# A four-layer graph network on one core: counting edges between message products, and finding inverse degrees inside layer 0

## What was changed

In words: (1) PE counts three groups behind each of 22 tiles of layer 0's messages, and the remaining 32 groups after them. (2) The second pass over the groups is gone. Inverse degrees are split into three bf16 parts, written to DRAM and read back as rows of a table (`inv_rows`: a type and a part on each partition, copied for each of four columns). ACT makes 0/1 rows of the edges' types early on, which go to DRAM and come back as `typ_rows`, into the place of the weights of layers 2 and 3; those are loaded after layer 0's last select. (3) In layer 0, DVE builds a `selector` for each tile; one PE product per group (`select`) puts, for each edge of four columns, the row of inverse degrees of its type in PSUM, one group ahead; DVE's `find` then makes S and, by the running sum, the edge's inverse degree, which later layers use as before. (4) In layer 0, DVE's norm comes after a tile's last find, and a tile's messages two tiles after it on PE. (5) A tile's first column is rounded down to a multiple of four. (6) Buffers are placed anew.

```diff
+LATE, FEW = 3, 3
...
-TB_COLS = 29
+TB_COLS = 32
...
SP:
-            for l in range(L):
+            for l in range(L // 2):
...
+            sp.wait_ge(s["nat_hot"], R)
+            for r in range(R):
+                for a, b in ((0, even), (even, NG)):
+                    sp.dma_start(hot_rows[r]...[a:b], nat_hot[a:b, r, :]...).then_inc(s["hot_saved"], 16)
+            sp.wait_ge(s["hot_saved"], 16 * 2 * R)
+            sp.wait_ge(s["typ_zero"], 1)
+            for q in range(J):
+                for part in range(3):
+                    sp.dma_start(typ_rows[...], hot_rows[:, q, :]).then_inc(s["ld_typ"], 16)
...
+            convert(0)
+            sp.wait_ge(s["t_sel"], total)
+            for l in range(L // 2, L):
+                for k in range(KH):
+                    sp.dma_start(wts[:, l, k, 0:R * D]..., weights[l, :, k * P:(k + 1) * P, :]...).then_inc(s["ld_w2"], 16)
+                    sp.dma_start(wts[:, l, k, R * D:NB], roots[l, k * P:(k + 1) * P, :]).then_inc(s["ld_w2"], 16)
+            with sp.Fori(1, L) as l:
+                convert(entry(sp, l + T_LC, 0, L * NT * CYC))
POOL:
+            pool.memset(typ_rows_f, 0.0).then_inc(s["typ_zero"], 1)
+            pool.memset(inv_rows[:], 0.0).then_inc(s["inv_zero"], 1)
PE:
             for t in range(NT):
                 if t + 1 < NT:
                     turn(t + 1, t + 1)
                 node_products(t, t, 0, t - 1 if t > 1 else None)
+                if t >= LATE:
+                    for g in range(counted, counted + FEW):
+                        count(g)
+                    counted += FEW
+            for g in range(counted, NG):
+                count(g)
+            pe.wait_ge(s["ld_typ"], 16 * 3 * J)
...
+            def select(t, c, v):
+                pe.wait_ge(s["sel_ready"], t + 1)
+                pe.wait_ge(s["S_ready"], v + 1)
+                pe.sem_inc(s["passed"], 1)
+                nc.tensor.matmul(rowb[:], typ_rows[:, bass.ds(c * ROW, P)], inv_sel[:, t % 2, :, :].rearrange("p j n -> p (j n)"),
+                                 start=True, stop=True).then_inc(s["t_sel"], J)
...
+            def messages(t):
+                e = t + NT
+                turn(e, t)
+                node_products(e, t, 1, e if t == 0 else e - 1)
...
+                for t in range(NT):
+                    lo_t, last_t, w_t = visits
+                    if t > 0:
+                        pe.wait_ge(s["y_ready"], t + (NT - 1))
+                    root_product(0, t)
+                    select(t, lo_t + J, w_t + lo_t + J)
+                    four(t, lo_t, t % 2, w_t + lo_t, gb_t + lo_t)
+                    with pe.Fori(lo_t + J, last_t, J) as c:
+                        select(t, c + J, w_t + c + J)
+                        four(t, c, 1 - t % 2, w_t + c, gb_t + c)
+                    if t + 1 < NT:
+                        visits = tile_visits(pe, t + 1)
+                        select(t + 1, visits[0], visits[2] + visits[0])
+                    four(t, last_t, t % 2, w_t + last_t, gb_t + last_t)
...
+                    if t > 1:
+                        messages(t - 2)
+                messages(NT - 2)
+                messages(NT - 1)
...
+            pe.wait_ge(s["ld_w2"], 16 * (L // 2) * KH * 2)
ACT:
+                if e == 0:
+                    act.wait_ge(s["hot_saved"], 16 * 2 * R)
...
-            act.wait_ge(s["tab_ready"], 1)
+            act.wait_ge(s["made"], 1)
...
+            for r in range(R):
+                nc.scalar.activation(nat_off[:, r % 2, :], nat_typ, ACT.Abs, scale=-1.0, bias=iota[0:NG, r:r + 1])...
+                nc.scalar.activation(nat_hot[:, r, :], nat_off[:, r % 2, :], ACT.Relu, scale=-1.0, bias=ones[0:NG, 0:1])...
...
+            for i in range(3):
+                act.wait_ge(s["inv_split"], i + 1)
+                act.dma_start(inv_tab[i].rearrange("r (h n) -> h r n", n=HS), inv_parts[:, i, :, :]).then_inc(s["inv_saved"], 16)
+            act.wait_ge(s["inv_saved"], 16 * 3)
+            for q in range(J):
+                act.dma_start(inv_rows[q * ROW:q * ROW + 3 * R, :], inv_tab.rearrange("i r n -> (i r) n")).then_inc(s["inv_rows"], 16)
...
+            for t in range(NT):
+                elu_exp(t)
+                if t > 0:
+                    rows_out(0, t - 1)
+            rows_out(0, NT - 1)
DVE:
+            col(v.tensor_scalar(coli[:, 0:1], c(19), 0.0, None, ALU.add))
+            col(v.tensor_scalar(coli[:, 1:2], coli[:, 0:1], J.bit_length() - 1, None, ALU.logical_shift_right))
+            col(v.tensor_scalar(c(19), coli[:, 1:2], float(J), None, ALU.mult))
...
+            def selector(t):
+                v.tensor_tensor(inv_sel[:, t % 2, :, :], inv_rows[:, t * P:(t + 1) * P]..., quarter[:]..., ALU.mult).then_inc(s["sel_ready"], 1)
+
+            def find(t, c, w, at, back):
+                for j in range(J):
+                    if back:
+                        dve.wait_ge(s["agg_mm"], w + (j + 1 + BIAS - back * J))
+                    if j == 0:
+                        dve.wait_ge(s["inv_add"], w + 1)
+                        dve.wait_ge(s["t_sel"], w + J)
+                        dve.sem_inc(s["passed"], 1)
+                    v.scalar_tensor_tensor(out=S[:, at * J + j, :], in0=iota[:, t * P:(t + 1) * P], scalar=dst_c[:, bass.ds(c + j, 1)],
+                                           in1=rowb[:, j * P:(j + 1) * P], op0=ALU.is_equal, op1=ALU.mult,
+                                           accum_out=found[:, bass.ds(w % (2 * J) + j, 1)]).then_inc(s["S_ready"], 1)
+                dve.wait_ge(s["S_ready"], w + (J + 1))
+                dve.wait_ge(s["inv_add"], w + (J + 1))
+                dve.sem_inc(s["passed"], 1)
+                v.tensor_tensor(inv_c[:, bass.ds(c, J)], inv_c[:, bass.ds(c, J)], found[...], ALU.add).then_inc(s["inv_add"], J)
...
+            selector(0)
+            for t in range(NT):
+                lo_t, last_t, w_t = tile_visits(dve, t)
+                find(t, lo_t, w_t + lo_t, t % 2, 2)
+                with dve.Fori(lo_t + J, last_t, J) as c:
+                    find(t, c, w_t + c, 1 - t % 2, 1)
+                if t + 1 < NT:
+                    selector(t + 1)
+                find(t, last_t, w_t + last_t, t % 2, 0)
+                if t > 0:
+                    layer_norm_elu(0, t - 1, tile_end(t - 1), features(t - 1))
+            layer_norm_elu(0, NT - 1, tile_end(NT - 1), features(NT - 1))
```

More of the change, by code:

```diff
@@ L484, in _ @@
                 node_products(t, t, 0, t - 1 if t > 1 else None)
-            pe.wait_ge(s["y_ready"], NT)
-            nc.tensor.matmul(cnt_ps, zeros[:, 0:NH], zeros[:, 0:P], start=True, stop=True)
-            with pe.Fori(0, NG // 2) as two:
-                for half in range(2):
-                    g = two * 2 + half
-                    pe.wait_ge(s["hot_ready"], g + 1)
-                    for j in range(J):
-                        m = nc.tensor.matmul(cnt_ps, hot_s[:, half, j, :], hot_n[:, half, j, :],
-                                             start=False, stop=True, skip_group_check=True)
-                    m.then_inc(s["cnt_mm"], 1)
@@ L639, in _ @@
             act.dma_start(x1_rows, X[:].rearrange("p t d -> p (t d)")).then_inc(s["x1_saved"], 16)
-            with act.Fori(0, NG // 2) as two:
-                for half in range(2):
-                    g = two * 2 + half
-                    act.wait_ge(s["hot_tr"], g + 3)
-                    act.wait_ge(s["inv_mm"], g + 1)
-                    nc.scalar.activation(hot_t[:, half, :], (rowb, tr)[half][:].bitcast(BF16)[0:NH, 0:GE], ACT.Copy).then_inc(s["hot_t_ready"], 1)
+            act.wait_ge(s["inv_zero"], 1)
+            for i in range(3):
[4 more added lines that the diff above has]
+                act.dma_start(inv_rows[q * ROW:q * ROW + 3 * R, :], inv_tab.rearrange("i r n -> (i r) n")).then_inc(s["inv_rows"], 16)
             def elu_exp(el):
@@ L976, in _ @@
                     hot(hot_n[:, half, :, :], g, 1, P).then_inc(s["hot_ready"], 1)
+            v.memset(inv_c, 0.0)
+            v.tensor_reduce(quarter[:], ident[:].rearrange("p (q k) -> p q k", q=J), AX.X, ALU.add).then_inc(s["made_quarter"], 1)
             dve.wait_ge(s["cnt_mm"], NG + 2)
[L978 removed]
+            v.tensor_scalar(cntm, cnt_ps, 1.0, None, ALU.max).then_inc(s["cnt_max"], 1)
             dve.wait_ge(s["cnt_max"], 1)
[L980 removed]
@@ L999, in _ @@
-            span_hot(0, 0)
-            span_hot(1, 1)
-            with dve.Fori(0, NG // 2 - 1) as two:
-                for half in range(2):
-                    g = two * 2 + half
-                    span_hot(g + 2, half)
-                    find(g, half)
-            find(NG - 2, 0)
-            find(NG - 1, 1)
-            dve.wait_ge(s["inv_found"], NG + 2)
-            dve.wait_ge(s["ld_par"], 48)
+            v.reciprocal(invd, cntm).then_inc(s["inv_ready"], 1)
+            dve.wait_ge(s["inv_ready"], 1)
@@ new lines, in find @@
+            def find(t, c, w, at, back):
+                for j in range(J):
+                    if back:
```

(3 more changed lines are left out.)

235 lines of the change are left out of this document (128 added, 107 removed).

## What the kernel has to compute

```python
def _rgcn_layer(X, W, root, bias, gamma, beta, src, dst, etype, inv_deg):
    h = jnp.einsum('ni,rio->rno', X, W)
    msg = h[etype, src] * inv_deg[:, None]
    agg = jax.ops.segment_sum(msg, dst, num_segments=X.shape[0])
    out = agg + X @ root + bias
    ...
    return jax.nn.elu(layernorm(out) * gamma + beta) + X
...
cnt = cnt.at[dst, edge_type].add(1.0)
inv_deg = 1.0 / jnp.maximum(cnt[dst, edge_type], 1.0)
for l in range(4):
    X = _rgcn_layer(X, ...)
```

## The kernel as it stood

| | us |
|---|---|
| median of 3 runs (lowest, highest) | 2628.98 (2628.79, 2634.01) |
| the profiled execution | 2628.71 |
| its span | 2626.9 |
| PE busy in it | 2162.1 (82%) |
| POOL busy | 1544.4 (59%) |
| DVE busy | 1449.0 (55%) |
| ACT busy | 276.9 (11%) |

### One profiled run, no edit

How to read it: one execution, slowest core, us unless ns; L and a number is a source line. 1 busy time by engine, 2 the same in 40 slices (tenths; PEclk the granted TensorE clock), 3 DMA queues, 4 the chain that set the end, 5 groups by cost and what they waited for, 6 DMA issues and landing times.

```text
span 2626.9 us, 43114 instructions
## 1 busy us (share of the span) xinstructions
PE 2162.1 (82%) x7317; PEld 1284.5 (49%) x7320; DVE 1449.0 (55%) x4907; ACT 276.9 (11%) x538; POOL 1544.4 (59%) x1630
## 2 busy tenths in 40 slices
PE   4489667788888898888888989888889798887775
PEld 2254456664445554344455553445555444445554
DVE  6560999973445664234455652344556423456677
ACT  1114003310001111000011110000111100000000
POOL 3200600037777773777777737777777377777773
PEclk8589559996789998567889995678999956667778
DMA  5013300013444443334444433344444433334342
GB/s 165 0 41 144 130 8 0 0 42 106 120 129 138 145 149 96 105 105 121 129 136 146 145 104 104 106 120 129 138 145 147 140 110 104 105 104 121 105 121 64
DMA packets 103215, 280.43 MB, mean 107 GB/s; under 512 B 27676, under 2 KB 39050, under 8 KB 102798
## 3 DMA queue, kind: packets, MB, share of 16 engines
q0 software_dynamic: 75264, 205.62, 27.5%
q10 hardware_dynamic: 18224, 62.59, 6.2%
q1 hardware_dynamic: 9566, 10.42, 1.3%
HBM read 219.61 MB, written 58.91 MB: 106 GB/s over the span
## 4 chain that ended last, share of the span: by engine, by line
PE 50%; issue 13%; POOL 12%; DVE 9%; DMA 9%; DVEq 2%; POOLq 1%; ACT 1%; SPq 0%; ACTq 0%
PE acc L544 27%; POOL ring L335 12%; DMA ring<-h_rows,idx 8%; PE hp L463 8%; PE pw L463 7%; PE acc L533 3%; DVE S L993 3%; PE acc L536 2%; DVE hot_n L966 1%; DVE hot_s L966 1%; POOLq L204 1%; PE tr L452 1%; ACT XT L580 1%; DVEq L993 1%; PE pw L439 1%
## 5 line engine op out<-in xcount | busy, mean ns | idle before, releaser
L335 POOL DMA_INDIRECT ring<-h_rows,idx x1568 | 1506.3, 961 | 988.4 <-issue 715.2
L544 PE MATMUL acc<-ring,S 128*128 x3712 | 1247.8, 475 | 174.1 <-SPq L255 131.1
L1016 DVE TENSOR_SCALAR S<-iota,ecol 128x128 f32<-128x128 f32 x1856 | 611.7, 367 | 857.3 <-PE acc L544 753.8
L544 PEld LDWEIGHTS acc<-ring,S 128*128 128x128 f32 x3712 | 751.9, 224 | 662.0 <-issue 588.5
L463 PE MATMUL hp<-wts,XT 128*128 (+1 forms) x416 | 220.9, 681 | 22.4 <-ACT XT L580 22.4
L463 PE MATMUL pw<-wts,XT 128*128 (+1 forms) x384 | 197.9, 663 | 20.3 <-ACT XT L580 20.3
L533 PE MATMUL acc<-wts,XT 128*128 (+1 forms) x400 | 121.6, 432 | 62.3 <-issue 62.3
L966 DVE TENSOR_TENSOR hot_s<-iota,place 128x400 bf16<-128x400 f32 x196 | 111.5, 569 | 90.6 <-PE acc L494 85.8
L463 PEld LDWEIGHTS hp<-wts,XT 128*128 128x128 f32 x416 | 86.9, 220 | 126.2 <-issue 126.2
L533 PEld LDWEIGHTS acc<-wts,XT 128*128 128x128 f32 x400 | 81.0, 210 | 118.9 <-issue 110.0
L651 ACT ACTIVATE work<-work 128x256 f32<-128x256 f32 x100 | 41.7, 417 | 899.6 <-DVE work L1045 890.3
(11 more groups left out here) (243 smaller groups left out, 1085.6 us busy)
## 6 DMA issues: line engine op xcount, KB each, us to landing
h_rows<-hst ACTq DMA_DIRECT2D x100, 512.0 KB, 3.0
ring<-h_rows,idx POOLq DMA_INDIRECT x1568, 2.8
wts<-weights SPq DMA_DIRECT2D x32, 128.0 KB, 2.8
x_rows<-X ACTq DMA_DIRECT2D x1, 3200.0 KB, 10.0
wts<-x_rows ACTq DMA_DIRECT2D x1, 3200.0 KB, 11.5
X<-x SPq DMA_DIRECT2D x1, 3072.0 KB
out<-X ACTq DMA_DIRECT2D x2, 1024.0 KB
wts<-roots SPq DMA_DIRECT2D x8, 128.0 KB, 3.0
```

The source lines that it names most:

```text
L335: pool.indirect_dma_start(ring[:, k, :], None, h_gather, bass.IndirectOffsetOnAxis(ap=idx[:, g * J + j:g * J + j + 1], axis=0)).then_inc(l ...
L544: nc.tensor.matmul(accs[t % 2][:, 0:D], S[:, at * J + j, :], ring[:, bass.ds((c + j) % SLOTS, 1), :].rearrange("p a d -> p (a d)"), start= ...
L1016: v.tensor_scalar(S[:, at * J + j, :], iota[:, t * P:(t + 1) * P], dst_c[:, bass.ds(c + j, 1)], inv_c[:, bass.ds(c + j, 1)], ALU.is_equal, ...
```

## Timing with the edit

Run time went down by 3.6%.

The changed kernel takes 2535.09 us (median of 4 runs, 2534.79 to 2537.18) against 2628.89 before in the same comparison: a ratio of 0.9639, 95% interval 0.9625 to 0.9653, 93.8 us less. The forecast was 69 less, 2560, and the range held.

The account below looks back on a forecast made before the run. The prediction took POOL's gathers to bound the layers, with none running during the look-ups; -30 counting, -173 look-ups, +127 layer 0, +7 later layers and +0.5 sum to -69, from 2629 to 2560 us, range 2490 to 2620.

Parts of the forecast that it names:

- the look-ups with no gather beside them: Last count to first aggregate product: look-ups replaced by a trip to DRAM, 188 us becoming 15 (12 to 29), -173.
- Counting: Messages and counting stage: three counts behind each of 22 message tiles, 32 after; counting costs 76 instead of 106, -30.
- Costed at nothing: Start of the kernel: eight activations for edge types and two memsets taken as free, ACT and POOL having idle time.
- Layer 0's length: Layer 0, up to layer 1's first gather: 611 us instead of 484, +127.
- the clock loss: Layer 0's late tiles: a tenth of the work at PE's lower clock level, giving 17.0 us per tile.
- The 16.2 at full clock: Layer 0's late tiles: one round over the engines for a tile of three groups takes 16.2 us without clock loss.
- PE ... stands until F + 5.6: Late tile: PE waits for ACT's copy of X until 5.6 us after F, the end of the previous tile's last find.
- ready ... by F + 2.7: Late tile: PE finishes select, last group and transposes 2.7 us after F, the end of the previous tile's last find.
- Gathers did not set the late tiles: Denies the first rival: gathers still set layer 0, the round being hidden; 2441 us, chance 0.18.
- finds don't slow them: Denies the third rival: finds slow layer 0's gathers to 1.65 us each, as the comparisons did; 2591 us, chance 0.12.
- The slower case: Second rival: PE stays at the lower clock through layer 0; 2818 us, chance 0.07.
- Layers 1 to 3: Later layers: two added groups in late tiles cost up to 3.7 us in layers 1 and 2, less in the last; +7.

Follow-up runs that it names:

- few0: The changed kernel with no count behind the messages, all 98 behind the last one; ratio 0.9747 to the kernel before, 28 us more than the changed kernel.
- zero_act: The changed kernel with POOL's two zeroings of the table rows moved to ACT; ratio 0.9624 to the kernel before, 4 us less than the changed kernel.
- pe_bounds: The changed kernel with PE's loads of the next tile's bounds moved ahead of its group loop; ratio 0.9798 to the kernel before, 42 us more than the changed kernel.
- round_only: The kernel before with only each tile's first column rounded down to a multiple of four; ratio 1.0036 to it, 9 us more.
- late_all: The changed kernel with ACT's X copy first, PE's and DVE's bounds loaded earlier, root and bias behind the first group; ratio 0.9532 to the kernel before.
- split: The changed kernel with the first of a tile's three counts between the halves of its message products; ratio 0.9562 to the kernel before, 2512.9 us.

## Looking back

### Why the prediction was right

**Bounds and sum.** The step from which the gain came, the look-ups with no gather beside them, was right in place and size: 188 us became 17, forecast 15. Two of the other terms were close (-24 for -30, +9 for +7), the second of them by luck (see layers 1 to 3).

**Counting.** Each tile of messages took 5.78, forecast 5.51, with PE standing 1.25 for the third count as worked out. The first gather came at 323.4, forecast 312. (Two sums slip by 3 us: 22 x 1.85 gives 41, of which 38 is carried to that gather, and 357 + 186 is 543, not 546. Neither matters here.) Behind the sum is another limit than it says: the early tiles move with the later of the ring's 36th column and the first aggregate (few0), so a microsecond of counting or of the trip isn't a microsecond of the end. In the changed kernel the two are level (376.08 for the 37th gather, the first products at 370.4 to 374), which is why the sum held.

**Costed at nothing, wrongly.** The zeroings were put down as free because POOL was idle; what they cost was DVE, whose two operations took 7.2 us longer beside them (zero_act: 5.24 + 1.92). So the stage up to the first message product became 4.8 longer where 0.5 was forecast; with the zeroings on ACT that product comes at 171.56, ahead of the kernel before (173.28). The cover to ask for was not POOL's own idle time but who works beside it. The Trainium skill, SBUF — State Buffer, section "SBUF: two separate sides", says that a DVE operation in its two-port mode and a GpSimd operation hold a shared pair of ports for a whole instruction, and that an operation with two SBUF inputs does so only against a GpSimd operation that reads SBUF. The trace fits this: 5.66 beside a zeroing of 5.64, and 0.69 for the one with two inputs; that the conversion runs in the two-port mode is read from its stretching and shown by no run. The prediction weighed that section for the gathers alone, and named neither that mode nor the condition.

**Layer 0's length: +127 forecast, +90 measured.** The step that failed most is the clock loss, "I take a tenth of the work at the lower of the two levels, 17.0": late tiles ran at 1.00, in 15.6 to 16.0. The 16.2 at full clock was right in size but not in its parts. "PE ... stands until F + 5.6" holds (products at 875.01, 5.4 after the last find's end at 869.65); that PE is "ready ... by F + 2.7" does not, for its bounds took 1.63 where 0.4 was given to all loads. By chance this broke the stand in two. pe_bounds makes the forecast's situation, one stand of 2.63, and has nearly the forecast's round, 17.3, but with 1.7 of clock in it where 0.8 was given. Each group more cost 3.2 us (18.9 less 15.7), forecast 2.9. From the end of tile 4 on PE (560.4) to that of tile 24 (919.0) the 20 rounds took 358.6 us, forecast 381: of the 22 us too much, 16 are the clock's (20 x 0.8). The tail from there to layer 1's first gather took 25.5, forecast 27. The other 13 are in tiles 0 to 4, which took 190 us (370.4 to 560.4), forecast 203. That they ended at 560 as forecast is luck: they began 13 us later than forecast, and PE was done some 4 us behind the start of their last gather (556.11), where 14 behind its landing was given.

**Rivals.** Gathers did not set the late tiles: PE's last wait for one is at 503 (0.18), and from 763 to 838 POOL stands 3 to 6 us a tile for PE. Tiles 0 to 4 do move with the gathers (few0). They stood 1.26 apart beside finds (143 columns from 376.08 to 556.11), so finds don't slow them; the clock in the message stage was 0.98. The slower case, the lower clock through layer 0, did not come; pe_bounds showed a part of it, a mean of 0.90 from 572 to 953.

**Layers 1 to 3.** +8.6, forecast +7; but 6.3 of it lie in layer 3, where "less" than 3.7 was expected, and 2.2 in layers 1 and 2, where up to 3.7 each was: the sum is near by luck. The groups make most of the 6.3 (round_only); which wait in layer 3 was not tried.

### What to carry over

Read the stands of PE by their places, not by their sum: in pe_bounds taking away one wait joined two into one, the clock fell behind it in every late tile, and the shorter list of waits gave the longer time. A round over four engines has several late ones beside each other; alone, each edit met the next (6, 7 and -42 us alone, 28 together with DVE's own edit). And a cover is to be sought on the neighbour too: 8.7 us of work on an idle POOL cost DVE 7.2.

### What was not expected of the hardware

A program's own loads of bounds from its table cost 1.6 us on PE (pe_bounds: the idle of 1.63 ahead of the select is gone) and some 1.8 on DVE (late_all: 2.03 became 0.19) for three numbers, and are put down as "issue". A single-input DVE conversion of 98x512 stretched from 0.42 to 5.66 us beside a zeroing. In pe_bounds one stand of about 2.63 us in a tile cost 1.7 us of clock each time; in the changed kernel 1.63 and 0.87 with 2.7 us of products between cost nothing, though pieces like these were followed by a fall in single tiles of few0, split and zero_act.
